# Attention and expert kernel on eight cores: step 1 of three groups lowered by VectorE, the maxima spread one step sooner, six more banks filled by ScalarE

**Trace summary.** How to read it: one execution, slowest core, us unless ns; L and a number is a source line. 1 busy time by engine, 2 the same in 40 slices (tenths; PEclk the granted TensorE clock), 3 DMA queues, 4 the chain that set the end, 5 groups by cost and what they waited for, 6 DMA issues and landing times.

```text
span 236.9 us, 3529 instructions; the slowest of 8 cores (233.8 to 236.9 us)
## 1 busy us (share of the span) xinstructions
PE 225.8 (95%) x1016; PEld 167.0 (71%) x1016; DVE 176.2 (74%) x305; ACT 150.9 (64%) x428; POOL 149.5 (63%) x154
## 2 busy tenths in 40 slices
PE   7299989999999999999999999999999999999995
PEld 4177876888686858876777776777667767678663
DVE  1369899946959896897799899969994577373422
ACT  4337965686865768767665855593658958454540
POOL 1048979835976866653978899689668998510000
PEclk9769999999999999999999999999999999999999
DMA  5989610720050000000999999925999760000001
GB/s 149 150 247 330 239 44 1 223 89 0 3 178 0 0 3 0 0 0 17 319 349 182 158 154 178 200 112 93 152 147 226 155 140 3 0 0 3 0 1 44
DMA packets 6914, 25.41 MB, mean 107 GB/s; under 512 B 1392, under 2 KB 2032, under 8 KB 4976
## 3 DMA queue, kind: packets, MB, share of 16 engines
q0 software_dynamic: 1152, 8.65, 22.8%
q1 hardware_dynamic: 5744, 16.54, 22.4%
HBM read 33.58 MB, written 0.26 MB: 143 GB/s over the span
## 4 chain that ended last, share of the span: by engine, by line
PE 66%; POOL 12%; DVE 6%; issue 5%; DMA 5%; ACT 3%; SPq 2%; DVEq 0%; POOLq 0%; ACTq 0%
POOL work L1162 8%; PE banks L506 7%; PE banks L510 7%; PE banks L513 7%; PE banks L497 6%; DMA kv_plain<-in_wv 5%; PE banks L776 4%; PE banks L642 4%; PE banks L544 3%; PE banks L673 3%; PE banks L573 3%; PE banks L602 3%; PE banks L598 3%; PE banks L600 3%; PE banks L639 2%
## 5 line engine op out<-in xcount | busy, mean ns | idle before, releaser
L1162 POOL TENSOR_TENSOR work<-work_plain,work 128x512 fp32r<-128x512 f32 x48 | 61.6, 1292 | 21.8 <-ACT work L981 14.3
L978 ACT ACTIVATE work_plain<-banks 128x512 f32<-128x512 f32 x48 | 28.9, 602 | 27.2 <-DVE banks L1386 24.5
L1313 DVE TENSOR_REDUCE mx<-banks 128x1 f32<-128x512 f32 (+1 forms) x48 | 31.7, 684 | 6.6 <-PE banks L573 6.5
L981 ACT ACTIVATE work<-banks 128x512 fp32r<-128x512 f32 x48 | 28.9, 603 | 0.0
L1095 POOL TENSOR_TENSOR work_plain<-work_plain 128x512 f32<-128x512 f32 x16 | 23.6, 1477 | 7.5 <-issue 5.2
L1379 DVE TENSOR_TENSOR banks<-banks,work_plain 128x512 f32<-128x512 f32 x39 | 26.9, 691 | 1.0 <-ACT work_plain L978 0.6
L506 PE MATMUL banks<-work 128*128 128x512 f32 x92 | 26.9, 409 | 0.0
L510 PE MATMUL banks<-work 128*128 128x512 f32 x92 | 25.3, 391 | 0.0
L513 PE MATMUL banks<-work 128*128 128x512 f32 x92 | 25.2, 390 | 0.0
L896 ACT ACTIVATE work_plain<-banks 128x128 f32<-128x128 f32 x64 | 17.1, 294 | 11.8 <-PE banks L497 7.1
L1086 POOL TENSOR_TENSOR rr<-sse,mhalf 128x4 f32<-128x4 f32 x16 | 18.0, 1128 | 10.3 <-ACT sse L899 10.3
(11 more groups left out here) (167 smaller groups left out, 499.1 us busy)
## 6 DMA issues: line engine op xcount, KB each, us to landing
kv<-in_wexp POOLq DMA_DIRECT2D x5, 1088.0 KB, 17.3
work_plain<-in_wq SPq DMA_DIRECT2D x4, 1024.0 KB, 7.5
work_plain<-in_wo SPq DMA_DIRECT2D x4, 1024.0 KB, 10.7
q_plain<-in_ctxt SPq DMA_DIRECT2D x8, 256.0 KB, 3.5
work_plain<-in_sw SPq DMA_DIRECT2D x1, 1536.0 KB, 12.1
work<-in_wexp POOLq DMA_DIRECT2D x1, 1088.0 KB, 14.8
kv_plain<-in_wk SPq DMA_DIRECT2D x4, 256.0 KB, 5.3
kv_plain<-in_wv SPq DMA_DIRECT2D x4, 256.0 KB, 10.3
```

The lines of the kernel that those rows point to most:

```text
L978: act.activation(p[:, s % RING], ps_s[s % RING], ACT.Exp, scale=SCALE).then_inc(p_done, 1)
L981: act.activation(ph[:, s % RING], ps_s[s % RING], ACT.Exp, scale=SCALE).then_inc(ph_done, 1)
L1162: pool.tensor_tensor(pl[:, s % RING], p[:, s % RING], ph[:, s % RING].bitcast(F32), ALU.subtract)\
L1313: dve.tensor_reduce(mx[:, g % 2, heads[0]:heads[1], c:c + 1].rearrange("p h a -> p (h a)"), ps_m[max_bank(j)][:, 0:count * n].rearrange("p ...
```

**Timings so far.**

| quantity | value |
|---|---|
| device time, median of 3 (range) | 237.85 us (237.82 to 237.99) |
| the profiled execution: its time / span of its slowest core | 238.67 us / 236.9 us |
| TensorE busy in the span | 225.8 us (95%) |
| VectorE busy | 176.2 us (74%) |
| ScalarE busy | 150.9 us (64%) |
| GpSimd busy | 149.5 us (63%) |
| granted TensorE clock, means of the eight cores | 0.985 to 0.999 |
| `shift` matmul (L613) | 11 of them |
| lowering on VectorE (L1386) | 30 of them, median 0.70 us (24) and 0.69 us (6) |

**Reference program.**

```python
# attention: 16 query heads in 4 groups that share a key/value head; 1024 context keys + 512 own keys
q = rope(rms_norm((layernorm(x) @ Wq.T)))
k = rope(rms_norm(concat([ctx, layernorm(x)]) @ Wk.T))
v = concat([ctx, layernorm(x)]) @ Wv.T
scores = einsum('bhqd,bhkd->bhqk', q, k) * SCALE
attn = einsum('bhqk,bhkd->bhqd', softmax(scores), v)
x = x + attn @ Wo.T
# then: a shared SwiGLU network and 8 experts, top 2 of them for each token
x = x + ffn(layernorm(x))
```

**Modification.** Three tables of constants are changed, and one condition. Step 1 of groups 1, 2 and 3 moves from the `shift` matmul to VectorE (its addition comes in VectorE's pass for the last step of the group before). The matmul that spreads the maxima comes after step 9 in place of step 10, and ScalarE's copy of them after step 10 in place of step 11. Step 7 of group 0, steps 6 and 8 of groups 1 and 2 and step 7 of group 3 move from VectorE to ScalarE's filling. The other steps stay as they were. In all, the `shift` matmuls go from 11 to 8, VectorE's additions from 30 to 27 and ScalarE's fillings from 7 to 13.

```diff
-VEC_SHIFT = ((5, 6, 7, 8, 10, 11), (2, 3, 4, 5, 6, 7, 8, 9, 11), (2, 3, 4, 5, 6, 7, 8, 9, 11), (2, 3, 6, 7, 8, 9))
-ACT_SEEDS = ((9,), (10,), (10,), (4, 5, 10, 11))
+VEC_SHIFT = ((5, 6, 8, 10, 11), (1, 2, 3, 4, 5, 7, 9, 11), (1, 2, 3, 4, 5, 7, 9, 11), (1, 2, 3, 6, 8, 9))
+ACT_SEEDS = ((7, 9), (6, 8, 10), (6, 8, 10), (4, 5, 7, 10, 11))
...
-MAX_SPREAD = 10
+MAX_SPREAD = 9
+MAX_COPY = 10
...
-                    if s == 2 or (kt == KT - 1 and g + 1 < KVH):
+                    if s == 2 or (kt == MAX_COPY and g + 1 < KVH):
                         spread = 0 if s == 2 else g + 1
                         act.wait_ge(max_spread, spread + 1)
```

More of the change, by code:

```diff
@@ L98 @@
 EARLY_LOADS = (8, 10)
-VEC_SHIFT = ((5, 6, 7, 8, 10, 11), (2, 3, 4, 5, 6, 7, 8, 9, 11), (2, 3, 4, 5, 6, 7, 8, 9, 11), (2, 3, 6, 7, 8, 9))
-ACT_SEEDS = ((9,), (10,), (10,), (4, 5, 10, 11))
+VEC_SHIFT = ((5, 6, 8, 10, 11), (1, 2, 3, 4, 5, 7, 9, 11), (1, 2, 3, 4, 5, 7, 9, 11), (1, 2, 3, 6, 8, 9))
+ACT_SEEDS = ((7, 9), (6, 8, 10), (6, 8, 10), (4, 5, 7, 10, 11))
 VEC_STEPS = tuple(g * KT + kt for g in range(KVH) for kt in VEC_SHIFT[g])
 ACT_STEPS = tuple(g * KT + kt for g in range(KVH) for kt in ACT_SEEDS[g])
-MAX_SPREAD = 10
+MAX_SPREAD = 9
+MAX_COPY = 10
 assert not any((s - RING) % KT == 0 or s in VEC_STEPS for s in ACT_STEPS)
-assert min(VEC_SHIFT[0]) >= 5 and all(min(v) >= 2 for v in VEC_SHIFT)
+assert min(VEC_SHIFT[0]) >= 5 and all(min(v) >= 1 for v in VEC_SHIFT)
 HALVES = tuple(slice(j * D // 2, (j + 1) * D // 2) for j in range(2))
```

**After the run.** New time over old: 0.9972, so close to no change.

The whole change took 237.28 us (median of 9 runs, 236.97 to 237.70), the kernel before 237.91 us beside it (237.70 to 238.05). The ratio is 0.9972 with a 95% interval of 0.9963 to 0.9981: 0.66 us less, 0.45 to 0.88 us by the interval. The profiled execution took 237.51 us, its slowest core (core 3) has a span of 235.7 us.

What follows compares the result with a forecast made beforehand. The prediction took TensorE, at full granted clock, to bound the kernel where the change acts. From 237.85 us it subtracted 0.7 us for three shift matmuls and 0.4 us of stalls, giving 236.75 us, predicted as 236.8 us, range 235.7 to 238.0 us.

Steps and rivals of the forecast that it cites:

- What bounds the stretch: Where the change acts, TensorE bounds the kernel at full granted clock; a 512-column matmul follows the previous one after 0.23 us.
- The 23.9 of 25 us: In the profile's second window, 104 matmuls at 0.23 us each were said to account for 23.9 of TensorE's 25 us.
- Three matmuls, 0.7 us less: Three shift matmuls removed from TensorE's queue, each 0.23 us, were to take 0.7 us off the path.
- VectorE's addition ahead of its maxima: At each group's end, a 0.7 us addition hardly delays the next lowering, since VectorE already idles 0.44 us there.
- 0.4 us of stalls back from the fillings: Six steps lose the VectorE-to-ScalarE handover and VectorE's queue shortens; some 0.4 us of TensorE's 4.5 us wait for GpSimd returns.
- the 4.5 us of a row of weight loads: Before the third value matmul, TensorE was said to stand 4.5 us, in ten pieces, for GpSimd's rest.
- The earlier spread and copy, taken as free: At group ends, the earlier spread needs the maxima about 2 us sooner; no cost for it entered the sum.
- VectorE has the maxima just in time: At group ends, VectorE was said to have the maxima just in time for a spread needing them about 2 us sooner.
- The way to the other side: Fillings ahead of ready exponentials, plus the addition, delay GpSimd's rest: 1.8 us cost, 238.9 us; slower by over 0.2%: 0.13.
- The sum: Whole kernel: 237.85 - 0.7 - 0.4 = 236.75 us, predicted as 236.8 us.

**Why the prediction was right in its sum and wrong in its terms.**

The main cause of the measured outcome is that six additions left VectorE for ScalarE, and TensorE stands less in groups 0 to 2. With the six fillings by ScalarE alone, and all 11 shift matmuls kept, the kernel took 0.9938 of its time before (0.9916 to 0.9959), and 0.9946 (0.9926 to 0.9966) when run again. The attention stretch, from the first score matmul to the last value matmul, fell from 99.20 us to 97.80 and 97.89 us. The whole change only reaches 0.9972 and a stretch of 98.0 us, since its other half, step 1 on VectorE with the earlier spread and copy of the maxima, costs more than it brings.

- **What bounds the stretch.** The forecast was that TensorE bounds it, and that a matmul costs 0.23 us of its queue, not the 0.40 us it is shown long. That held for the most part. The 23.9 of 25 us are a little too much: 8 of the 104 matmuls have 128 columns and start 0.11 us apart, which makes it 23.0 us. And from a share so high it did not follow that taking matmuls out shortens the stretch: at the end of a group TensorE waits for GpSimd's rest or for ScalarE's copy of the values, and a matmul taken out just before lengthens that wait.
- **Three matmuls, 0.7 us less.** This term was mis-sized. With the six fillings in place, lowering step 1 on VectorE in place of the matmul brought 0.28 us with the early copy of the maxima (stretch 98.28 to 98.00 us) and 0.29 to 0.38 us with the late one (97.80 or 97.89 to 97.51 us). VectorE's addition ahead of its maxima was forecast to cost hardly anything; no loss by it shows. At the end of group 2 the saved 0.23 us came back as a wait for ScalarE's copy of the values, which grew from 0.33 to 0.35 us up to 0.57 us.
- **0.4 us of stalls back from the fillings.** This term was mis-sized too: it measured 1.31 to 1.40 us in the stretch. With step 7 of group 0 alone filled by ScalarE the stretch was 0.80 us shorter, since its addition stood ahead of a reduction for which TensorE stood, and ahead of an exponential. The prediction looked only at waits for GpSimd, and took the 4.5 us of a row of weight loads for time in which TensorE stands. Counted from starts, the third value matmuls lost 1.9 us before and 1.2 us with the six fillings alone. It also left out a row of the same view, the stall of the maxima matmul for VectorE's reduction (0.26 us in the trace of before); such matmuls lost 0.9 us before and 0.5 us with the fillings, counted in the same way. The 0.4 us were also an estimate without a run or a place in the timeline behind it.
- **The earlier spread and copy, taken as free.** This is the step that failed outright. With the fillings in both, the early place cost 0.39 to 0.48 us of the stretch with the step 1 matmul kept and 0.49 us with the addition. The larger part is on ScalarE, at the end of group 1: the copy, moved from behind the exponentials of step 11 to ahead of them, delays them by about 0.6 us, GpSimd by as much, and TensorE stands for GpSimd. That VectorE has the maxima just in time held at the ends of groups 1 and 2, but not of group 0: there the spreading matmul stands for them and about 0.17 us is lost. Spread and copy were only moved together, so their shares are read from traces and not measured apart.
- **The way to the other side.** ScalarE's own work in front of ready exponentials was named, with the fillings as culprits. It was the copy of the maxima that did it. With the fillings alone the stretch was the shortest but for the whole change with the late copy, so what harm they do is smaller than their gain.
- **The sum.** Forecast were 0.7 + 0.4 = 1.1 us less, 236.8 us. In the stretch it was 1.15 us less, and 1.20 us in a second profile, made of 1.31 to 1.40 less by the fillings, 0.39 to 0.48 more by the earlier spread and copy and 0.28 less by step 1. That this is near the forecast is luck: the fillings brought 0.9 to 1.0 us more than forecast, the three matmuls 0.4 us less, and the early place cost 0.4 to 0.5 us that stood in the sum as nothing. The time came to 237.28 us, or 0.66 us less: about 0.3 us of the gain was lost as the store of the output took longer, and what is known of that stands in the last section.

The Trainium skill, "Perfetto Trace Analysis", section "Identifying the Most-Contended Engine", says that the matmul busy share is no good measure of how near the limit TensorE is. The trace agrees that it is none. The page gives as the reason that pipelined matmuls look smaller in a trace; here it is the other way round, and the measurement decides: the rows, whose ends are modelled, draw a matmul 0.40 us long while the next starts after 0.23 us, so that of the 0.42 us lost at one maxima matmul of the kernel before only 0.26 us is shown as idle. The same page's section "Optimization Strategy" tells to find the gaps on the bounding engine and what blocks it; done here for each step, by starts, that leads to the fillings and to the early spread and copy.

**What to carry to other kernels.**

Work out the gain of taking instructions off the bounding engine at the very place where they stand: if another engine's chain ends last there, the saving comes back as a wait. When an operation is moved to another place in an in-order queue, ask what is now behind it; with a copy of 0.6 us, and the matmul that feeds it, placed one step sooner, ahead of two exponentials and not behind them, the attention took 0.4 to 0.5 us longer. A change with two halves should be measured by halves, as a right total can hide that one half loses.

**What the runs showed of the hardware.**

**The end of the kernel.** After the last value matmul TensorE's work runs alike before and after, within 0.03 us up to the last matmul. Yet the span ends 33.5 to 33.6 us after that matmul before, and 33.7 to 34.1 us in two profiles of the whole change. The difference is the store of the output. The DMA view from 230 us to the end, before (core 1; packets, MB, share; then the two stores, median us to landing):

```profile
q1 hardware_dynamic: 288, 0.26, 9.6%
...
out<-xres SPq DMA_DIRECT2D x2, 128.0 KB, 1.8
```

And with the whole change (core 3):

```profile
q1 hardware_dynamic: 288, 0.26, 9.8%
q14 instruction: 1, 0.01, 0.4%
...
out<-xres SPq DMA_DIRECT2D x2, 128.0 KB, 2.1
```

One packet of the instruction queue falls in that window with the whole change; before, the last such packet falls between 225 and 231 us. In all three profiles of kernels that have both the fillings and step 1 on VectorE, on all eight cores, that packet falls 2.2 to 2.5 us before the end and the stores take 2.0 to 2.2 us. In the six others it does not, and they take 1.8 to 1.9 us. So about 0.3 us of what the attention gained is lost at the end. That the packet is the cause fits all nine profiles but was not tried by itself. Of the 1.15 us, 1.15 - 0.3 = 0.85 us is then left, inside the 0.45 to 0.88 us of the measured interval.

**A filled bank.** Score matmuls that add to a bank which ScalarE has written keep the usual spacing of 0.23 us, and ScalarE's filling takes about 0.6 us, against 0.7 us for VectorE's addition; what differs is which queue it stands in, and that the filling is done before the scores are there, not after.
